# Two-block transformer kernel: zero fill by transfers, a reordered start of the attention loop, weighted sums in one bank, last stage's copies and affines on VectorE

## The diff under test

- q_pad and k_pad are no longer set to zero by DVE and POOL. POOL clears hid[1] (a quarter of the size), and two transfers copy it over both; the second group's gelu waits for them.
- At the start of stage c the order on PE is: scores of row 0, half of b_down(2), four turns of x, the other half, turned maxima of row 0, scores of row 1, project_q(1), b_down(3). DVE and SP are reordered with it.
- The weighted sums of a row go to bank 7 as one group (before: banks 1 and 3), the turn of the normalised output (back_b) stands between the two slots, one step later, and what follows it (projection, residual, statistics) is one step later too.
- Behind the loop DVE copies the weighted sums and does the affines of the last stage (before: ACT), and the order there is new.

The diff, cut:

```diff
-            sp.wait_ge(s["pad_zero"], 2)
+            zeros = hid[1][:].rearrange("p f b n -> p (f b n)")
+            sp.wait_ge(s["zero_ok"], 1)
+            for to in (q_pad, k_pad):
+                sp.dma_start(to[:].rearrange("p t b n -> p t (b n)"), zeros.unsqueeze(1).broadcast_to((128, 4, B * N)))\
+                    .then_inc(s["pad_zero"], 16)
+
...
-                if b > 3:
-                    pe.wait_ge(s["c_oT"], 2 * (b - 3))
...
-                nc.tensor.transpose(ps[0:16, 6, 3 * N:4 * N], nm[b % 2][:], ident[:]).then_inc(s["c_NT"], 1)
-
-            def weighted(b, e, to, at=0):
+                nc.tensor.transpose(ps[0:16, 6 if b else 7, 3 * N:4 * N], nm[b % 2][:], ident[:]).then_inc(s["c_NT"], 1)
+
+            def weighted(b, to):
                 v = vx[b // G % 2][:, b % G].rearrange("n (e j s c) -> n e j s c", e=2, j=4, s=2)
                 p = pT[b % 2].rearrange("n (e s) j q -> n e j s q", e=2)
-                for s2 in range(2):
-                    for j in range(4):
-                        ins = mm(ps[32 * j:32 * j + 32, to, at:at + N], v[:, e, j, s2], p[:, e, j, s2],
-                                 start=(s2 == 0), stop=(s2 == 1), skip_group_check=True)
+                for e in range(2):
+                    for s2 in range(2):
+                        for j in range(4):
+                            ins = mm(ps[32 * j:32 * j + 32, to, N * e:N * e + N], v[:, e, j, s2], p[:, e, j, s2],
+                                     start=(s2 == 0), stop=(s2 == 1), skip_group_check=True)
                 ins.then_inc(s["c_PV"], 1)
...
-                if b in (13, 15):
-                    pe.wait_ge(s["d_h"], (b - 11) // 2)
+                if b == 13:
+                    pe.wait_ge(s["d_h"], 1)
                 if b >= 4:
                     back_a(b - 4)
                 turn_maxima(b - 1)
                 if b >= 5:
-                    pe.wait_ge(s["c_onT"], b - 4)
+                    back_b(b - 5)
                 if b + LEAD < B:
                     pe.wait_ge(s["c_h"], b + LEAD)
                     turn_x(b + LEAD)
-                if b >= 5:
-                    back_c(b - 5)
+                if b >= 6:
+                    back_c(b - 6)
 
             def behind(b):
 
-                pe.wait_ge(s["c_max"], 4 * b + 2)
-                pe.wait_ge(s["c_exp"], 4 * (b - 2) + 2)
                 if b >= 3:
                     pe.wait_ge(s["c_v"], (b - 3) // G + 1)
-                    weighted(b - 3, 0, 1)
-                    weighted(b - 3, 1, 3)
-                if b + LEAD < B:
-                    pe.wait_ge(s["c_h"], b + LEAD + 1)
-                if b >= 4:
-                    back_b(b - 4)
+                    pe.wait_ge(s["c_h"], min(b + LEAD + 1, B))
+                    if b >= 5:
+                        pe.wait_ge(s["c_onT"], b - 4)
+                    if b >= 6:
+                        pe.wait_ge(s["c_at"], b - 5)
+                    pe.wait_ge(s["c_exp"], 4 * (b - 2))
+                    weighted(b - 3, 7)
                 project(b)
...
-            b_down(2)
-            pe.wait_ge(s["c_q"], 1)
-            for b in range(G, 2 * G):
-                turn_x(b)
 
             pe.wait_ge(s["aug_in"], 3 * 16)
+            pe.wait_ge(s["c_k"], 1)
             pe.wait_ge(s["b_gelu"], FC * 4)
             pe.wait_ge(s["c_qs"], 16)
             pe.wait_ge(s["c_ks"], 16)
             whole_scores(0)
-            b_down(3)
-            pe.wait_ge(s["c_vinit"], 4)
-            pe.wait_ge(s["c_k"], 1)
-            pe.wait_ge(s["c_h"], 2 * G)
+            b_down(2, range(2))
+            for b in range(G, 2 * G):
+                turn_x(b)
+            b_down(2, range(2, 4))
             turn_maxima(0)
             whole_scores(1)
+            project_q(1)
+            b_down(3)
             pe.wait_ge(s["c_nm"], 1)
-            project_q(1)
             turn_x(LEAD + 1)
             pe.wait_ge(s["c_q"], 2)
             project(1)
...
-                if b in (12, 14):
+                if b == 12:
                     pe.wait_ge(s["c_nm"], b)
                     pe.wait_ge(s["c_on"], b - 3)
-                    m_norm("d_", (b - 12) // 2, 6)
+                    m_norm("d_", 0, 6)
...
             turn_maxima(B - 1)
+            back_b(B - 5)
+            back_c(B - 6)
+            pe.wait_ge(s["c_max"], 4 * B)
+            pe.wait_ge(s["c_v"], B // G)
+            pe.wait_ge(s["c_exp"], 4 * (B - 2))
+            weighted(B - 3, 4)
+            m_norm("d_", 1, 5)
+            shifted(B - 1)
+            pe.wait_ge(s["c_exp"], 4 * (B - 1))
+            whole_scores_t(B - 1)
+            back_a(B - 3)
+            back_b(B - 4)
             back_c(B - 5)
...
+            pe.wait_ge(s["c_at"], B - 1)
             back_c(B - 1)
+            pe.wait_ge(s["c_on"], B)
+            m_norm("d_", 2, 6)
+            for f in range(1, FC):
+                d_up(1, f)
             d_down(0, 5)
...
-            def back_o(b, e, of, at=0):
-                act.wait_ge(s["c_PV"], 2 * b + (e + 1 if b < B - 2 else 2))
-                a(oT[b % 2][:, e], ps[:, of, at:at + N], ACT.Copy).then_inc(s["c_oT"], 1)
+            def back_o(b):
+                act.wait_ge(s["c_PV"], b + 1)
+                for e in range(2):
+                    a(oT[b % 2][:, e], ps[:, 7, N * e:N * e + N], ACT.Copy).then_inc(s["c_oT"], 1)
...
-                    projected(b - 5)
+                    turned_o(b - 5)
                 if 0 < b and b + LEAD < B:
                     front_h(b + LEAD)
+                if b >= 6:
+                    projected(b - 6)
                 if b >= 2:
                     weights_of(b - 2, 0, T_BANK[0])
                     weights_of(b - 2, 1, T_BANK[1])
                 if b >= 3:
-                    back_o(b - 3, 0, 1)
-                    back_o(b - 3, 1, 3)
-                if b >= 4:
-                    turned_o(b - 4)
...
-                if b in (12, 14):
-                    affine("d_", (b - 12) // 2, 3, bank(6))
+                    affine("d_", 0, 3, bank(6))
...
-                affine("d_", g, 3, bank(6))
...
-            v.memset(q_pad[:].rearrange("p t b n -> p (t b n)"), 0.0).then_inc(s["pad_zero"], 1)
...
-                v.tensor_copy(nmT[b % 2][:], ps[0:16, 6, 3 * N:4 * N]).then_inc(s["c_nm"], 1)
+                v.tensor_copy(nmT[b % 2][:], ps[0:16, 6 if b else 7, 3 * N:4 * N]).then_inc(s["c_nm"], 1)
...
+            def sums(b):
+                dve.wait_ge(s["c_PV"], b + 1)
+                v.tensor_copy(oT[b % 2][:].rearrange("c e n -> c (e n)"), ps[:, 4, 0:2 * N]).then_inc(s["c_oT"], 2)
+
+            def d_affine(g, of):
+                dve.wait_ge(s["d_T"], g + 1)
+                for j in range(G):
+                    b = G * g + j
+                    ins = v.tensor_scalar(hT[g % 2][:, j], bank(of)[:, j], scale[:, 3, b:b + 1], shift[:, 3, b:b + 1],
+                                          ALU.mult, ALU.add)
+                ins.then_inc(s["d_h"], 1)
 
...
             turned_max(B - 1)
             normalise(B - 4)
+            sums(B - 3)
+            d_affine(1, 5)
+            normalise(B - 3)
+            next_statistics(B - 6)
+            sums(B - 2)
+            normalise(B - 2)
             next_statistics(B - 5)
-            normalise(B - 3)
+            sums(B - 1)
+            normalise(B - 1)
+            d_norm(2)
             next_statistics(B - 4)
-            d_norm(2)
-            normalise(B - 2)
             next_statistics(B - 3)
-            normalise(B - 1)
+            d_affine(2, 6)
             next_statistics(B - 2)
             next_statistics(B - 1)
             d_norm(3)
-            for g in range(3):
+            d_residual(0, 0, G)
+            d_affine(3, 6)
+            for g in range(1, 3):
                 d_residual(g, 0, G)
             d_residual(3, 0, 2)
             d_residual(3, 2, 2)
...
-            p.memset(k_pad[:].rearrange("p t b n -> p (t b n)"), 0.0).then_inc(s["pad_zero"], 1)
+            p.memset(hid[1][:].rearrange("p f b n -> p (f b n)"), 0.0).then_inc(s["zero_ok"], 1)
...
-                if b >= 5:
-                    residual(b - 5)
-                if b in (9, 13):
-                    root(3, (b - 9) // G, s["d_pow"])
+                if b >= 6:
+                    residual(b - 6)
```

More of the change, by code:

```diff
@@ L26 @@
 T_BANK = (2, 5, 2, 3)
-UP_BANK = (0, 2, 3, 1, 4)
+UP_BANK = (5, 2, 3, 0, 1) + (4, 2, 3, 0, 1) * 3
 DOWN_BANK = (5, 7)
@@ L146, in build @@
             ident_ok half_ok spare_ok stats_ok film_mm film_one film_ok silu_e silu_one silu_ok
-            ada_mm ada_ok gate_ok  wvp_mm wvp_ok bias_ok bcol_ok pbias_ok pad_zero aug_ok aug_out aug_in maskb_ok c_vinit
+            ada_mm ada_ok gate_ok  wvp_mm wvp_ok bias_ok bcol_ok pbias_ok zero_ok pad_zero aug_ok aug_out aug_in maskb_ok c_vinit
             a_pow a_xn a_xb a_T a_h a_Q a_K a_V a_qT a_kT a_v a_S a_max a_exp a_PT a_pT a_PV a_rden a_res
@@ L176, in _ @@
```

(173 more changed lines are left out.)

## The computation

```
block 0:  h = film(rmsnorm(x), cond);  x += softmax(hQ . hK^T / sqrt(128)) hV Wp + bias      (one head)
          h = film(rmsnorm(x), cond);  x += gelu(h W1 + b1) W2 + b2                          (128 -> 512 -> 128)
block 1:  shift, scale, gate (twice) = silu(cond) Wada + b
          h = layernorm(x)*(1+scale)+shift;  x += gate * (masked softmax attention, 16 heads of 8) Wp + bias
          h = layernorm(x)*(1+scale)+shift;  x += gate * (gelu_tanh(h W1 + b1) W2 + b2)
```

## The kernel as it stood

| what | value |
|---|---|
| time, median of 3 runs | 207.74 us (207.51 to 208.64) |
| profiled execution | 207.51 us, its span 205.6 us |
| PE busy | 174.1 us (85% of the span) |
| DVE busy | 123.3 us (60%) |
| ACT busy | 111.8 us (54%) |
| POOL busy | 104.2 us (51%) |
| chain that ended last | PE 71%, DVE 14%, ACT 7%, issue 4% |
| maxima, DVE, line 967, 64 of 128x512 | 42.0 us busy, 683 ns each |
| gate broadcast, 2048 KB | 7.1 us from issue to landing |
| exp of the turned scores, ACT, line 706, 64 of 128x512 | 34.5 us busy, 597 ns each |

### Its profile

How to read it: one execution, slowest core, us unless ns; L and a number is a source line. 1 busy time by engine, 2 the same in 40 slices (tenths; PEclk the granted TensorE clock), 3 DMA queues, 4 the chain that set the end, 5 groups by cost and what they waited for, 6 DMA issues and landing times.

```text
span 205.6 us, 5630 instructions
## 1 busy us (share of the span) xinstructions
PE 174.1 (85%) x2218; PEld 132.8 (65%) x2218; DVE 123.3 (60%) x349; ACT 111.8 (54%) x283; POOL 104.2 (51%) x167
## 2 busy tenths in 40 slices
PE   0338999999699998498999999996989789969993
PEld 0334777768367796276777777775777654657693
DVE  5958569978204157545686668669797314276223
ACT  2014686790874651146667765663858766558410
POOL 8689993999910819840044433538162074383000
PEclk9999999999999999859999999999999999999999
DMA  5990000021810200200011001100000000001102
GB/s 128 412 374 11 0 2 5 6 45 38 325 83 0 102 3 2 92 17 5 2 56 56 6 5 56 56 2 5 6 5 6 2 3 2 3 0 51 51 3 102
DMA packets 4134, 10.92 MB, mean 53 GB/s; under 512 B 524, under 2 KB 1116, under 8 KB 3804
## 3 DMA queue, kind: packets, MB, share of 16 engines
q1 hardware_dynamic: 3644, 8.83, 12.0%
q10 hardware_dynamic: 464, 1.73, 2.3%
HBM read 7.24 MB, written 1.09 MB: 41 GB/s over the span
## 4 chain that ended last, share of the span: by engine, by line
PE 71%; DVE 14%; ACT 7%; issue 4%; POOL 1%; DMA 1%; SPq 0%; ACTq 0%; POOLq 0%
PE ps L337 11%; PE ps L289 7%; PE ps L299 7%; PE ps L308 7%; PE ps L281 7%; DVE nm L967 5%; PE ps L402 4%; PE ps L239 4%; PE ps L341 4%; PE ps L227 4%; ACT hT L632 4%; DVE q_pad L808 3%; ACT shared L706 3%; PE ps L331 2%; PE ps L265 2%
## 5 line engine op out<-in xcount | busy, mean ns | idle before, releaser
L967 DVE TENSOR_REDUCE nm<-ps 128x4 f32<-128x512 f32 x64 | 42.0, 683 | 18.8 <-PE ps L337 18.5
L706 ACT ACTIVATE shared<-ps 128x512 f32<-128x512 f32 x64 | 34.5, 597 | 28.0 <-PE ps L341 28.0
L337 PE MATMUL ps<-k_pad,q_pad 32*128 32x128 f32 x512 | 36.9, 291 | 6.6 <-DVE nm L967 3.0
L337 PEld LDWEIGHTS ps<-k_pad,q_pad 32*128 32x128 f32 x512 | 31.4, 194 | 14.8 <-issue 7.1
L341 PE MATMUL ps<-q_pad,k_pad 32*128 32x128 f32 x512 | 36.8, 292 | 0.4 <-ACT oT L716 0.4
L1141 POOL TENSOR_TENSOR gated<-attn,gate 128x128 f32<-128x128 f32 x16 | 7.3, 454 | 52.6 <-ACT attn L722 52.5
L341 PEld LDWEIGHTS ps<-q_pad,k_pad 32*128 32x128 f32 x512 | 31.0, 194 | 1.3 <-issue 1.3
L1056 POOL TENSOR_TENSOR rstd<-var_eps,half 128x4 f32<-128x4 f32 x16 | 16.3, 1022 | 23.1 <-DVE var_eps L831 15.7
L632 ACT ACTIVATE hT<-ps,shift,scale 128x128 f32<-128x128 f32 x48 | 18.1, 463 | 13.3 <-PE ps L227 13.1
L402 PE MATMUL ps<-shared,vx 128*32 128x128 f32 x512 | 17.3, 276 | 0.0
L299 PE MATMUL ps<-hT,W 128*128 128x512 f32 x32 | 15.3, 603 | 1.6 <-ACT hT L632 1.6
(11 more groups left out here) (116 smaller groups left out, 335.3 us busy)
## 6 DMA issues: line engine op xcount, KB each, us to landing
gate<-gates SPq DMA_DIRECT2D x1, 2048.0 KB, 7.1
xs<-x SPq DMA_DIRECT2D x4, 256.0 KB, 9.1
gate<-mask ACTq DMA_DIRECT2D x1, 1024.0 KB, 9.2
q_pad<-apT SPq DMA_DIRECT2D x4, 256.0 KB, 2.4
k_pad<-apT SPq DMA_DIRECT2D x4, 256.0 KB, 2.4
W<-weights SPq DMA_DIRECT2D x1, 768.0 KB, 11.8
out<-xs SPq DMA_DIRECT2D x3, 256.0 KB, 2.3
W<-weights SPq DMA_DIRECT2D x1, 512.0 KB, 10.6
```

The lines of the kernel that those rows point to most:

```text
L337: return mm(bank(to)[:, t], q_pad[some, t, b], k_pad[some, t, b], start=True, stop=True, skip_group_check=True)
L706: a(pT[b % 2][:, r], bank(of), ACT.Exp, scale=HD ** -0.5).then_inc(s["c_exp"], 1)
L967: v.tensor_reduce(nm[b % 2][:, 4 * r:4 * r + 4], bank(of), AX.X, ALU.max, negate=True).then_inc(s["c_max"], 1)
```

## Timing with the edit

Faster: a run takes 7.0% less time than it did.

The changed kernel takes 193.41 us (median of 4, 193.36 to 194.37); the kernel before, measured with it, 208.17 us (207.51 to 208.64). The ratio is 0.9304, 95% interval 0.9261 to 0.9347. The profiled executions took 193.36 us after (span 191.6 us) and 207.51 us before (span 205.6 us), so the two traces differ by 14.0 us. The medians differ by 14.8 us, as the profiled execution of the kernel before was its fastest.

A forecast was written before the change was run, and what follows sets the result against it. TensorE was taken to bound the kernel where the change acts, except three places where it waits; gains of 3.5, 5.5, 0.5 and 1 to 2 us summed to about 10.5 to 11.5, cut to 9.7: 198.0 us, range 194.5 to 202.5.

The forecast's parts named there:

- Head: Start of the kernel: without DVE's zero fill of q_pad the statistics start some 3.5 us earlier; gain 3.5 us.
- Ramp: Start of stage c, 79.3 to 86.3 us: about 4 us of waiting covered, 1.5 to 2 of slow rounds gone; gain 5.5.
- Loop: Rounds of stage c: weighted sums stop holding back the first slot but wait for three ScalarE copies; gain 0.5 us.
- the fear that the chain through bank 7 would stall each step: Slower case: each of 14 rounds stalls about 1 us and early loads slow by 3 us, about 210 us; chance 0.04.
- Last stage: End of the kernel: the wait for ScalarE's affines, such as 1.16 us, goes to DVE and is covered; gain 1 to 2.
- Something will be lost at new waits: Whole kernel: a deduction for new waits, from a sum of about 10.5 to 11.5 us to a gain of 9.7.

## Review

### Why the prediction was wrong in size

The main cause of the measured outcome: TensorE, which bounds this kernel, waits far less at the start, at the beginning of the attention loop (stage c) and behind that loop, and its clock no longer falls at the beginning of the loop (1.00 granted, where it was 0.79 and 0.73): it stands idle for 22.1 us of the span instead of 31.5, and is busy for 169.5 us instead of 174.1. Of the 14.0 us between the two traces, 2.6 come from the head, 6.8 from the beginning of stage c, 4.6 from the end of the loop and the last stage. Undoing the zero fill alone cost 3.6 us, undoing the order at the start of stage c alone 6.3 us; with both undone, so that only the loop and the last stage were new, the kernel took 204.49 us against 208.16 before.

- "Head: 3.5 us." Half right. The statistics did start 3.6 us earlier (5.78 against 9.36), and the 8 MB of transfers, 31 us until the second had landed, cost nothing that the traces show. But only 2.6 us of it reached the first MLP group. The trace shows a new collision: with the shift, a VectorE operation on 128x16 elements met GpSimd's clearing of a buffer and took 1.88 us, ending with it, where it had taken 0.23. TensorE waited 1.1 us for what stood behind it, and its lead over the kernel before fell there from 3.74 to 2.45 us. With the operation moved out of the way that wait vanished, yet the kernel took the same 193.5 us: in that run's trace TensorE came to full clock at 18.6 us instead of 16.4, its first scores came 0.6 us later for it, and 0.4 us more went behind them. So what the collision costs the whole kernel stays open. The Trainium skill, SBUF — State Buffer, section Who interferes with whom, says that a VectorE instruction in a two-port mode, which tensor_scalar can enter, and GpSimd take a shared pair of ports under an exclusive lock, so that the one that comes second blocks for the whole instruction; the trace agrees in that the operation, a tensor_scalar, ended at 28.16 us and the clearing at 28.12, but does not show the mode.
- "Ramp: 4 us of waiting and 1.5 to 2 us of slow clock." Right in mechanism, and short by about 0.6 us: from the first MLP group to the second step of the attention loop the change gained 4.65 us and in the step behind it another 1.5. Between 79.3 and 86.3 us TensorE did not mostly wait, as was read: it was busy for 3.5 of the 7.0 us. Three unused matmuls in the pause of the kernel before kept the granted clock at 1.00 instead of 0.79 and 0.73 and brought the loop forward by 2.25 us, so the clock was worth 2.25 and, by subtraction, the wait about 3.9. The Trainium skill, TensorE: Matmul & The Clock Gate, section What's actually happening, says that the low level is the default and activity lifts it; the traces agree, with 0.50 granted (1.2 of 2.4 GHz) from 85 to 90 us when the old order was put back alone, behind 5 us in which TensorE was busy for 2.59.
- "Loop: 0.5 us", and the fear that the chain through bank 7 would stall each step. Steps 4 to 11 took 36.34 us before and 36.36 after: the new chain costs nothing and brings nothing there. One wait did go, 0.65 us at the first step that had waited for the copied sums.
- "Last stage: 1 to 2 us." This is the step that failed, by size: the end brought 4.6 us. Behind the loop the time fell from 43.64 to 40.46 us, and the last five steps of the loop gave another 1.4. The reading went by one wait of the chain, 1.16 us for three affines, but the other waits of TensorE at the end stood in the same profile: 7.4 us in all from 135 us on, of which 3.8 are left. The 3.6 us behind the loop went whole: 1.6 for affines, 1.5 for ScalarE's copies of the projection, 0.5 for a normalisation. In the last five steps the waits stayed at 3.8 us; the change moves the second group's turn and affine from there to behind the loop, and how the 1.4 us divide is not shown. With the copies and affines back on ScalarE and the new order kept, the kernel took 194.10 us, so the change of engine is worth 0.7 to 0.9 us, and what is left of the gain behind the loop, 2.3 us, comes with the order: the outputs' chain, the third group's turn ahead of the remaining matmuls, the table for gelu loaded early.
- "Something will be lost at new waits", 0.8 to 1.8 us taken off the sum without a row behind it. About that much was lost: 0.9 us of the head, and 0.6 us late in the loop, where TensorE came 0.66 us earlier to VectorE's normalisation for the last stage and then waited 2.0 us for it instead of 1.4. So the deduction is not what put the forecast too high. Without it the sum would have been 196.2 to 197.2 us (207.74 less 11.5 to 10.5), still above the measured time; with 4.6 us for the last stage in place of 1.5, the forecast of 198.0 would have been about 194.9, inside its range.

What stays open: which single reordering behind the loop brought how much of the 2.3 us was not tried.

### What to carry to other kernels

Where one in-order engine bounds the kernel, sum all its waits in a stage from the waits view before pricing a reordering, not the one wait that the chain happens to name; here 7.4 us stood at the end, 3.6 of them behind the loop, and one of 1.16 us was priced. A pause of TensorE can cost twice, once as a wait and once as slow rounds behind it, and a few unused matmuls in the pause tell the two apart. Shifting a stage in time can bring together two instructions of other engines that did not meet before, so look at each small operation whose duration grew.

### What the runs showed of the hardware that was not expected

The same wait of TensorE, 2.0 us for VectorE in step 12, left the granted clock at 1.00 in the changed kernel and was followed by 0.60 and 0.72 over the next 5 us when only the loop and the last stage were new; the step then took 8.84 us instead of 7.25. What decides between the two, no run here shows. So undoing two parts of a change need not cost the sum of their prices. Three matmuls more made the kernel before 2.9 us faster. At its start TensorE ran at half its later rate (two 128x512 matmuls in 1.92 us, four in 1.88 later), and the moment of the rise differed between kernels: 16.4 us in the changed kernel, 18.6 with three small VectorE operations moved, 21.0 in the kernel before, 22.3 with the zero fill alone put back; a group of eight early matmuls took 1.05 us in the first of these and 1.68 in the second. And while 8 MB were copied from one SBUF buffer to two others, the queues moved 411 to 428 GB/s from 14 to 34 us, beside a stage in which TensorE was busy for 80% or more of each 4.8 us, without a wait on it that the traces show.
